# A bias added in SBUF instead of PSUM in one attention stage, and a new order of the steps in two

## What was changed

Two entries of `PLACES` are replaced, so the steps of the causal and of the relative stage stand in another order on each engine. The call of the relative stage drops `in_place=True`. With it the bias addition wrote its sum back to the PSUM pair, and the maximum and the subtraction read that pair. Without it the bias addition writes to the SBUF tile E; the maximum reads E, the subtraction reads E and writes it; a pair of score banks counts as emptied after the bias addition and no longer after the subtraction; and the bias addition waits, from the third tile on, for the transposition that read the same E two tiles before. The causal stage keeps `in_place=True`.

```diff
 PLACES = {
     "causal": (9.2, {
-            "QK": -2.8, "V": -2.2, "S0": -1.1, "S1": 3.1, "T0": 9.5, "T1": 11.2, "ZO": 17.0, "y": 20.3,
-            "var": 24.2, "bias0": 5.8, "max0": 6.6, "sub0": 6.9, "bias1": 8.0, "max1": 8.6, "sub1": 14.5,
-            "norm": 24.0, "close": 32.5, "kc": -1.5, "qc": -1.4, "vc": -0.4, "exp0": 9.0, "exp1": 13.6,
-            "T0c": 15.1, "T1c": 16.7, "z": 21.7, "sq": 25.1, "ln": 26.2, "kbd": 16.7, "vz": 19.2}),
+            "QK": 0.4, "V": 2.8, "S0": 3.6, "bias0": 4.3, "max0": 8.3, "sub0": 9.3, "exp0": 9.9, "T0": 13.6,
+            "S1": 7.5, "bias1": 11.2, "max1": 11.5, "sub1": 13.5, "exp1": 15.2, "T1": 14.4, "T0c": 16.0,
+            "T1c": 16.2, "kc": 0.0, "kbd": 1.1, "qc": 2.0, "vc": 2.5, "ZO": 21.3, "z": 25.0, "norm": 24.5,
+            "y": 23.9, "sq": 26.7, "var": 30.3, "ln": 31.4, "close": 31.9, "vz": 7.0}),
...
     "relative": (9.2, {
-            "QK": -2.7, "V": -2.0, "S0": -1.6, "S1": 6.4, "T0": 7.8, "T1": 12.8, "ZO": 16.6, "y": 23.9,
-            "var": 26.1, "bias0": -2.9, "max0": 0.3, "bias1": 3.1, "sub0": 2.2, "max1": 5.1, "sub1": 5.5,
-            "norm": 17.8, "res": 19.2, "close": 33.7, "kc": 1.1, "qc": 2.4, "vc": 1.9, "exp0": 12.0,
-            "exp1": 14.5, "T0c": 15.1, "T1c": 15.8, "z": 21.4, "sq": 26.6, "ln": 33.3, "kbd": 2.2, "vz": 7.1}),
+            "QK": 0.0, "V": 1.2, "S0": 4.5, "bias0": 6.9, "max0": 9.0, "sub0": 11.0, "exp0": 15.4, "T0": 14.1,
+            "S1": 8.7, "bias1": 9.9, "max1": 13.1, "sub1": 13.4, "exp1": 17.7, "T1": 17.8, "T0c": 19.2,
+            "T1c": 20.0, "kc": 2.8, "kbd": 11.2, "qc": 3.4, "vc": 4.0, "ZO": 20.6, "z": 25.4, "norm": 24.2,
+            "y": 23.8, "res": 27.3, "sq": 30.2, "var": 27.9, "ln": 31.1, "close": 32.9, "vz": 12.8}),
 }
...
             mha(nc, k, "L3_attn", False, "qkv", c(bq="L3_attn_bq", bk="L3_attn_bk", bv="L3_attn_bv"),
-                DH ** -0.5, PLACES["relative"], has_wo=False, bias=d["L3_attn_bias"], early=relative, ahead=(joint,), in_place=True)
+                DH ** -0.5, PLACES["relative"], has_wo=False, bias=d["L3_attn_bias"], early=relative, ahead=(joint,))
```

## The program it belongs to

```python
# layer 0, causal
scores = jnp.einsum('bhqd,bhkd->bhqk', Q, K) / scale
scores = jnp.where(causal, scores, jnp.float32(-100000.0))
A = jax.nn.softmax(scores, axis=-1)
out = jnp.einsum('bhsd,de->bse', jnp.einsum('bhqk,bhkd->bhqd', A, V), WO) + jnp.float32(h) * bO
...
# layer 3, relative
scores = jnp.einsum('bhid,bhjd->bhij', q, k) / jnp.sqrt(jnp.float32(dk))
bias = rel_emb[:, rel_idx]
attn = jax.nn.softmax(scores + bias[None], axis=-1)
out = jnp.einsum('bhij,bhjd->bhid', attn, v)        # heads side by side, no output projection
...
x = _layernorm(x + attention(x), axis=-1)
```

## Where the time went without the edit

| | us |
|---|---|
| median of 3 | 4856.12 (4855.61 to 4859.0) |
| profiled execution, time | 4859.0 |
| profiled execution, span | 4857.2 |
| busy in the span: TensorE, VectorE, ScalarE, GpSimd | 4473.8, 3444.7, 3084.8, 1469.0 |
| VectorE busy in 40 to 250 us (causal stage) | 194.23 of 210 |
| VectorE busy in 3650 to 3870 us (relative stage) | 214.24 of 220 |
| GpSimd busy in the same two stretches | 90.91, 100.09 |
| granted TensorE clock in the same two stretches | 1.00, 0.99 |

### Its profile

How to read it: one execution, slowest core, us unless ns; L and a number is a source line. 1 busy time by engine, 2 the same in 40 slices (tenths; PEclk the granted TensorE clock), 3 DMA queues, 4 the chain that set the end, 5 groups by cost and what they waited for, 6 DMA issues and landing times. The chain is left out here.

```text
span 4857.2 us, 101304 instructions
## 1 busy us (share of the span) xinstructions
PE 4473.8 (92%) x37631; PEld 2946.0 (61%) x37631; DVE 3444.7 (71%) x5379; ACT 3084.8 (64%) x5451; POOL 1469.0 (30%) x1948
## 2 busy tenths in 40 slices
PE   8999888899979997999999999779989989999888
PEld 6767656557767774444444444567657767777665
DVE  7977777567864336889999995663349966666748
ACT  6866667565664335888888888662347854444356
POOL 4434344114416770000000000037734422222327
PEclk9999989899989998999999999889999999999999
DMA  3000000000021113000000000311130000000110
GB/s 105 2 2 3 2 1 1 1 1 14 2 60 42 53 52 112 1 0 1 1 1 0 1 1 1 116 38 52 53 106 4 3 1 2 2 2 2 56 55 36
DMA packets 124460, 119.54 MB, mean 25 GB/s; under 512 B 19536, under 2 KB 104531, under 8 KB 123219
## 3 DMA queue, kind: packets, MB, share of 16 engines
q1 hardware_dynamic: 106576, 77.38, 5.2%
q0 software_dynamic: 17408, 35.69, 2.6%
HBM read 82.60 MB, written 30.41 MB: 23 GB/s over the span
## 5 line engine op out<-in xcount | busy, mean ns | idle before, releaser
L2279 POOL TENSOR_TENSOR L_xattn_E<-L_xattn_E,L_xattn_rz 128x256 f32<-128x256 f32 x16 | 10.2, 636 | 1274.6 <-DVE L_xattn_rz L2435 1274.6
L1355 POOL DMA_INDIRECT L_ffn_xg<-L_ffn_xrows,L_ffn_take x272 | 263.5, 969 | 280.6 <-DVE L_ffn_take L1650 198.4
L1419 PEld LDWEIGHTS L_ffn_ps<-L_ffn_early_down,L_ffn_mT 128*128 128x128 f32 x1904 | 247.2, 191 | 105.5 <-issue 79.6
L1361 POOL DMA_INDIRECT L_ffn_yrows<-L_ffn_yo,L_ffn_put x272 | 268.4, 987 | 99.8 <-issue 56.1
L1399 PE MATMUL L_ffn_ps<-L_ffn_up,L_ffn_xT 128*128 x544 | 259.1, 558 | 19.8 <-issue 8.1
L2515 POOL TENSOR_TENSOR L_xattn_E<-L_xattn_E,L_xattn_rz 128x1024 f32<-128x1024 f32 x64 | 123.7, 1932 | 470.5 <-DVE L_xattn_rz L2735 470.5
L1419 PE MATMUL L_ffn_ps<-L_ffn_early_down,L_ffn_mT 128*128 x1904 | 258.8, 276 | 2.7 <-DVE L_ffn_yo L1680 1.5
L1843 PE MATMUL L_attn_ps<-L_attn_mix,L_attn_wck 128*128 128x512 f32 x512 | 240.6, 592 | 0.0
L1859 PE MATMUL L_attn_ps<-L_attn_rl,L_attn_wcv 128*128 128x512 f32 x512 | 240.6, 592 | 0.0
L1509 ACT ACTIVATE L_ffn_mT<-L_ffn_ps 128x512 f32<-128x512 f32 x136 | 81.2, 597 | 236.3 <-PE L_ffn_ps L1408 236.3
L1669 DVE TENSOR_TENSOR L_ffn_m<-L_ffn_b,L_ffn_ps 128x512 f32<-128x512 f32 x136 | 93.5, 688 | 188.5 <-PE L_ffn_ps L1399 188.5
(11 more groups left out here) (615 smaller groups left out, 13233.4 us busy)
## 6 DMA issues: line engine op xcount, KB each, us to landing
L_ffn_row_hot<-L_ffn_yrows SPq DMA_DIRECT2D x32, 256.0 KB, 3.0
L_ffn_col_hot<-L_ffn_yrows SPq DMA_DIRECT2D x32, 256.0 KB, 3.4
L_ffn_w<-in_L_ffn_e_W SPq DMA_DIRECT2D x32, 256.0 KB, 4.4
L_ffn_xrows<-L_ffn_xtok SPq DMA_DIRECT2D x42, 192.0 KB, 2.1
L_ffn_xg<-L_ffn_xrows,L_ffn_take POOLq DMA_INDIRECT x272, 2.5
L_ffn_yrows<-L_ffn_yo,L_ffn_put POOLq DMA_INDIRECT x272, 2.3
main_x<-in_xT SPq DMA_DIRECT2D x8, 512.0 KB, 7.4
main_ctx<-in_ctxT SPq DMA_DIRECT2D x4, 1024.0 KB, 11.6
```

The source lines that it names most:

```text
L1355: pool.indirect_dma_start(xg[t % RING][:], None, xrows, bass.IndirectOffsetOnAxis(ap=take[:, t:t + 1], axis=0)) \
L1361: pool.indirect_dma_start(yrows, bass.IndirectOffsetOnAxis(ap=put[:, t:t + 1], axis=0), yo[t % RING][:], None).then_inc(scattered[t % RING ...
L1419: g = pe.matmul(ps[1][:, 3, 0:P], mT[u][0:rows[a], a * P:(a + 1) * P], down[a][:, bass.ds(at, P)], start=(a == 0), stop=(a == FT - 1))
```

## Measured

The kernel now needs 0.52% more time.

| | before | after |
|---|---|---|
| median, us | 4855.86 (4 runs) | 4883.9 (4880.25 to 4886.26, 4 runs) |
| ratio to before | | 1.0052 (95% interval 1.0038 to 1.0066) |
| span of the profiled execution, us | 4857.2 | 4883.3 |
| causal stage, its start to the next stage's | 5.58 to 306.80 | 5.73 to 323.25 |
| relative stage, its start to the next stage's | 3636.20 to 3924.16 | 3651.10 to 3951.03 |

The kernel became 28 us slower, 0.52%. Three more executions of the changed kernel took 4878.4, 4880.55 and 4880.74 us; the median of all seven is 4880.74 us, 25 us above the kernel before. The stage bounds come from the table load that opens a stage on ScalarE: the causal stage grew by 16.3 us, the relative one by 12.0 us, the rest of the span shrank by 2 us.

A forecast was written before the change was run, and what follows sets the result against it. VectorE was taken to bound both stages; 32 x 1.1 = 35 us of waiting for GpSimd, 0 for the causal stage and 3 us for less direct order gave 4856 + 38 = 4894 us, 8 times in 10 between 4858 and 4930.

The forecast's parts named there:

- The subtraction with both inputs in SBUF waits for GpSimd: Relative stage: first subtraction stands still during GpSimd's multiply for block-diagonal K, 1.1 us per tile (0 to 1.89), 35 us in all.
- The earlier freed PSUM pairs are worth nothing, VectorE was never waiting: Relative stage: PSUM pairs come free one maximum and one subtraction earlier, but no VectorE time is freed; six passes remain.
- The causal stage only changes its order, 0 with 10 us either way: Causal stage: same instructions, VectorE still waits 0.4 to 0.5 us per tile for the reciprocal; 0 for 32 tiles, 10 us uncertainty.
- 3 us for the less direct order around both stages: Around the causal and relative stages: the less direct order adds 3 us.
- The strongest way to the other side: Subtractions start ahead of GpSimd's multiply, causal stage loses 0.51 us idle per tile: 16 us faster, 4840 us; chance of faster 0.10.

## Afterwards

### Why the prediction was right in its direction and range, and where its steps missed

**The outcome and its cause.** The change made the kernel 28 us slower, 4883.9 instead of 4855.86 us (25 us by the median of all seven executions). Two things did it, in two stages. In the causal stage three VectorE steps got the same place in the schedule modulo its period, rounding decided their order, and in two tiles the next tile's bias addition came ahead of the subtraction that ScalarE and TensorE were waiting for. With two of those places moved, by 0.04 and 0.02, the kernel took 4870.93 us, 13.0 us less. In the relative stage the subtraction now has both inputs in SBUF and meets GpSimd's multiply, which spreads K into its block-diagonal tile; that costs 0.45 us per tile. With GpSimd only writing zeros at that point (the spread of K left out) the kernel took 4873.74 us, 10.2 us less, at 8.37 instead of 8.79 us per tile. With both edits it took 4861.21 us, 1.0009 times the kernel before (0.9999 to 1.0019).

**"The subtraction with both inputs in SBUF waits for GpSimd": right as a mechanism, its term too large.** The prediction took 1.1 us per tile, 35 us in all, an estimate between 0 and the multiply's 1.89 us, beside a VectorE multiply in the last stage that had waited about 0.9 us for GpSimd. The stage grew by 12.0 us. The step that failed is which one of the two begins first. The prediction had the first subtraction and GpSimd's multiply come due together, and counted the whole meeting as VectorE's loss. In the trace after the change the subtraction begins at 3776.74, the multiply at 3776.90, so GpSimd, which has time to spare, is the one to stand still: its multiply takes 2.81 us instead of 1.89. The prediction did not follow the delayed multiply on to the second subtraction, and that is where VectorE lost time: 1.67 us instead of 1.22, in 30 of 32 tiles. The Trainium skill, page "SBUF — State Buffer", section "Who interferes with whom", says that a VectorE instruction with two SBUF inputs contends with a GpSimd instruction that reads SBUF but not with one that only writes it, and that issue order decides who blocks. This case's traces agree with both: beside the multiply the one that began later grew (GpSimd's multiply to 2.81 us behind the first subtraction, the second subtraction to 1.67 us behind the multiply), and beside a memset neither did (1.21 and 0.95 us).

**"The earlier freed PSUM pairs are worth nothing, VectorE was never waiting": right in the old order, wrong as a statement on the change.** With the bias added in SBUF, a pair of PSUM banks is free for its next use before the maximum and the subtraction. The kernel before with the bias in SBUF alone measured 1.0002 of before (0.9992 to 1.0012). But in the new order the values' projection stands soon behind the scores, and with the bias in PSUM it waits 0.89 us for the subtraction, and VectorE behind it 0.87 us for the reciprocal of the sums; that kernel, the new order with the bias in PSUM, took 4908.0 us at 9.52 us per tile. The new order needs the SBUF operands, and pays less for them than it would without.

**"The causal stage only changes its order, 0 with 10 us either way": wrong, and outside that bound.** The stage grew by 16.3 us. The steady tile was read nearly right: 8.75 instead of 8.64 us, with a wait of 0.62 us for scores in place of the 0.51 us for the reciprocal, although the prediction expected the reciprocal's wait to stay. What it missed is that there is no one order: the second subtraction, the closing multiply and the next tile's bias addition have equal places modulo the period, and rounding sorts them differently from tile to tile. In the first tile in which the bias addition came first, VectorE waited 2.28 us for scores of the next tile, ScalarE 3.84 us and TensorE 2.63 us for the subtraction behind it, TensorE's granted clock fell while it stood and was 0.58 in the mean of the next 7 us, and 16 transpositions took 3.65 instead of 1.97 us. The closing multiplies there are 12.18 and 10.56 us apart, at the other such tile 13.35 and 9.36, where 8.75 is usual.

**"3 us for the less direct order around both stages": near in size.** With the tie gone the causal stage is 1.9 us longer than before, the steady tiles included. In the relative stage the first tile closes 6.6 us sooner after the stage's start (33.0 instead of 39.6 us), and the span from the 29th closing multiply to the last grows by 8.3 us (19.6 instead of 11.3). These two nearly cancel; 1.7 us are left.

So the total came out only 10 us below the forecast of 4894 us because a term that was too large by about 23 us met one that was missing with 13 to 16 us. That it lay this near is luck; the direction rests on a collision that was rightly foreseen, though at 10 to 12 us instead of 35. The strongest way to the other side, subtractions that never wait and a causal stage without idle time (4840 us), did not come about: the second subtraction took 1.67 us, and VectorE's idle time in the causal stage changed its cause but did not go.

### What to carry to other kernels

When a schedule is made by sorting numbers, look for equal ones and give them a tie-break by hand: here they cost 13 us, most of it in two tiles of 32, while the slower steady tile of the same stage and its later first closing multiply cost about 2 us. When two engines meet at a shared resource, find out from the start times which one comes first, and follow the delayed one to the next instruction that it meets; the first meeting may cost nothing and the second all of it. Where operands lie and the order of the steps have to be judged together: moving the operands alone changed nothing that can be measured (1.0002), but under the new order the old operands cost 24 us more than the new ones (4908.0 against 4883.9).

### What was not expected of the hardware

GpSimd's instruction is shown as busy while it stands still: 2.81 us for a multiply of 1.89, so a longer busy time there (1518.6 us in all against 1469.0) can mean waiting. In the changed relative stage GpSimd's eight small copies of V take 3.04 us, 2.25 in a tile of the kernel before, and they are part of the difference too:

```profile
3775.44 2.25 POOL L351 COPY L_attn_Vz<-L_attn_Vt 64x64 f32<-64x64 f32 x8 [0.39 <-PE L_attn_ps L434]
```

A longer case, not tested by any run but fitting the same wait: in the last stage of the kernel before, a VectorE multiply of the form that takes 0.63 us elsewhere in that stage lasted 10.31 us, while GpSimd worked through four instructions of 1.92 to 2.47 us with no gap between them:

```profile
4749.66 10.31 DVE L3373 TENSOR_TENSOR main_x<-main_x,L_combine_rs 128x512 f32<-128x512 f32 x1
```

A gap of 2.63 us on TensorE, at an otherwise full load, went with a granted clock of 0.58 in the mean of the 7 us behind it: the interval of 12.18 us with the wait was followed by one of 10.56 us with slow matmuls, where 8.75 us is usual. So beside the 3.4 us of the wait some 1.8 us went with the clock, though no run here has the wait without the dip. The size varies between executions: in the kernel where GpSimd only wrote zeros for K and in the one with the new order and the bias in PSUM, whose causal stage is the same, the same gap of 2.63 us and an interval of 12.19 us were followed by 9.50 and 9.39 us, and the clock was back at 1.00 sooner.
